# A graph, mixing and routed-FFN kernel: FFN columns taken four node tiles at a time, and the residual of three mixing layers added on TensorE

### What does this kernel compute?

```python
xn = layernorm(x)
# mixing branch, 4 layers, 8 heads, FF = 1024
for i in range(4):
    h = layernorm(x, ln1_g[i], ln1_b[i])
    x = x + linear_attention(h, Wq[i], Wk[i], Wv[i], Wo[i], bo[i])
    h = layernorm(x, ln2_g[i], ln2_b[i])
    x = x + (gelu(h @ W1[i] + b1[i]) @ W2[i] + b2[i])
# graph branch, 50,000 edges
logits = einsum('ehd,ehd->eh', q[dst], k[src]) / sqrt(32)
agg = segment_sum(softmax_over_dst(logits) * v[src], dst)
# after both: x = x + gnn(xn) + mix(xn)
# last FFN: y = gelu_tanh(ln(x) @ w1 + b1) @ w2 + b2, for the top half of the
# nodes by ln(x) @ wr, scaled by that weight, then the residuals
```

### What does the change do?

The FFN takes its tiles in units: one tile, then six units of four (in the last FFN the last unit is three and one). `up` makes one block of 128 hidden features for a whole unit, with 500 columns a matmul; ScalarE applies the gelu to the 500 columns in one instruction; `down` adds that block to all tiles of the unit, two steps later. In mixing layers 0 to 2 TensorE adds `xm` to the result with a matmul by the identity, and ScalarE copies the rows back; in layer 3 VectorE still adds. AHEAD goes from 10 to 11, the ring of normalised rows from 5 to 3 tiles, the hidden results in PSUM from four banks to two, and the results of `down` from two banks to four. `kmx` now lies in `BD`.

```diff
-AHEAD = 10
+AHEAD = 11
+RING = 3
+UNITS = ((0,),) + tuple(tuple(range(i, i + 4)) for i in range(1, NT, 4))
+LAST_UNITS = UNITS[:-1] + (UNITS[-1][:-1], UNITS[-1][-1:])
@@ SBUF and PSUM
-        xh = sb("xh", [P, G, HID])
+        xh = sb("xh", [P, RING, HID])
-        hT = sb("hT", [128, 4, C, P])
-        hg = sb("hg", [128, 2, KC, P])
+        hT = sb("hT", [128, C, 9, P])
+        hg = sb("hg", [128, 3, 4, P])
-        def psY(i):
-            return bank[6 + i % 2][0:P, 0:HID]
+        def psY(units, i):
+            u, j = place_in(units, i)
+            return bank[(6, 4)[u % 2] + j // 2][0:P, j % 2 * HID:(j % 2 + 1) * HID]
+        def psH(n, width):
+            return bank[2 + n % 2][:, 0:width * P].rearrange("p (j n) -> p j n", j=width)
@@ VectorE, mixing layers
                 def fed(i):
-                    v.wait_ge(y_done, L * NT + i + 1)
-                    if L + 1 == LAYERS:
-                        v.wait_ge(x_added, i + 1)
-                    nc.vector.tensor_tensor(xm[:, i, :], psY(i), xm[:, i, :], ALU.add).then_inc(y_free, 1)
+                    v.wait_ge(y_done, L * NT + bank_full(UNITS, i))
+                    v.wait_ge(x_added, i + 1)
+                    nc.vector.tensor_tensor(xm[:, i, :], psY(UNITS, i), xm[:, i, :], ALU.add).then_inc(y_free, 1)
-                        if i:
-                            fed(i - 1)
+                        if i >= 4 and L + 1 == LAYERS:
+                            fed(i - 4)
@@ ScalarE, mixing layers
+            def hidden(n, width, function, bias):
+                act.wait_ge(h_done, n + 1)
+                nc.scalar.activation(hg[:, n % 3, 0:width, :], psH(n, width), function, bias=bias).then_inc(hg_ok, 1)
+                def fed(i):
+                    act.wait_ge(y_done, L * NT + bank_full(UNITS, i))
+                    nc.scalar.activation(xm[:, i, :], psY(UNITS, i), ACT.Copy).then_inc(y_free, 1)
+                for u, unit in enumerate(UNITS):
+                    for k in range(KC):
+                        hidden(step(L, u, k), len(unit), ACT.Gelu, b1_mix[:, L, k:k + 1])
+                        if k % 2 == 0:
+                            if u + 1 < len(UNITS):
+                                turned(("f", L, UNITS[u + 1][k // 2]), gain2, shift2)
+                            continue
+                        if unit[-1] + 1 + (k + 1) // 2 < NT:
+                            f_rows(unit[-1] + 1 + (k + 1) // 2)
+                        if k // 2 < len(unit):
+                            i = unit[k // 2]
+                            if i + AHEAD + 1 < NT:
+                                turned(("q", L, i + AHEAD + 1))
...
+                            if i >= 4 and L + 1 < LAYERS:
+                                fed(i - 4)
+                            edge_weights(EDGES["f", L, i])
@@ TensorE
+            def up(n, u, k, keys):
+                if k == 0:
+                    pe.wait_ge(hT_ready, U[keys[-1]] + 1)
+                if n >= 2:
+                    pe.wait_ge(hg_ok, n - 1)
+                width, first = len(keys), 4 * (u % 2)
+                for c in range(C):
+                    ins = mm(psH(n, width), w_big[:, c, k * 128:(k + 1) * 128], hT[:, c, first:first + width, :], start=(c == 0), stop=(c == C - 1))
                 ins.then_inc(h_done, 1)
+            def down(n, k, layer, units, u):
+                unit = units[u]
+                if k == 0:
+                    for j in range(0, len(unit), 2):
...
+                        mm(bank[b][0:P, 0:w * HID].rearrange("p (j f) -> p j f", j=w), ones_row[0:65, :],
+                           b2_parts[0:65, layer, :].unsqueeze(1).to_broadcast([65, w, HID]), start=True, stop=False)
+                    if layer + 1 < LAYERS:
+                        for i in unit:
+                            mm(psY(units, i), ident[0:P, 0:P], xm[:, i, :], start=False, stop=False)
+                pe.wait_ge(hg_ok, n + 1)
+                for j, i in enumerate(unit):
+                    ins = mm(psY(units, i), hg[:, n % 3, j, :], w_down[:, k, :], start=False,
+                             stop=(k == KC - 1 and (j % 2 == 1 or j == len(unit) - 1)))
...
+                for u, unit in enumerate(UNITS):
+                    for k in range(KC):
+                        up(step(L, u, k), u, k, [("f", L, i) for i in unit])
+                        if k % 2 == 0 and u + 1 < len(UNITS):
+                            i = UNITS[u + 1][k // 2]
+                            turn_rows(w_f(L, i), ("f", L, i))
+                        if k % 2 and k // 2 < len(unit):
+                            i = unit[k // 2] + AHEAD
+                            if i < NT:
+                                attention(i)
+                            if i + 1 < NT:
+                                turn_queries(i + 1)
...
+                        if k >= 2:
+                            down(step(L, u, k - 2), k - 2, L, UNITS, u)
+                    for k in (KC - 2, KC - 1):
+                        down(step(L, u, k), k, L, UNITS, u)
```

More of the change, by code:

```diff
@@ L41 @@
 PARTS = (0, 32, 64)
[L42 removed]
+AHEAD = 11
 EARLY = 3
+RING = 3
+UNITS = ((0,),) + tuple(tuple(range(i, i + 4)) for i in range(1, NT, 4))
+LAST_UNITS = UNITS[:-1] + (UNITS[-1][:-1], UNITS[-1][-1:])
 CHUNKS = (2, 3, 5, 5, 5, 3, 2)
[L46 removed]
+OUT_PARTS = ((0, 5), (5, 10), (10, 15), (15, 20), (20, 24), (24, 25))
 SUMS_FROM = 16
@@ L105, in transposes @@
         add("f", L, 0)
[L106 to L111, removed]
+        for u, unit in enumerate(UNITS):
+            for k in range(KC):
+                if k % 2 == 0 and u + 1 < len(UNITS):
+                    add("f", L, UNITS[u + 1][k // 2])
+                if k % 2 and k // 2 < len(unit) and unit[k // 2] + AHEAD + 1 < NT:
+                    add("q", L, unit[k // 2] + AHEAD + 1)
     for i in range(NT):
@@ L114, in transposes, with place_in, bank_full @@
     return number
+def place_in(units, i):
+    return next((u, unit.index(i)) for u, unit in enumerate(units) if i in unit)
+def bank_full(units, i):
+    u, j = place_in(units, i)
+    return units[u][min(j | 1, len(units[u]) - 1)] + 1
 def gps_kernel(nc, A, out):
@@ L214, in gps_kernel @@
         nr_t = sb("nr_t", [P, NT])
-        kmx = sb("kmx", [P, HID])
+        BD = sb("BD", [128, C, 128])
+        kmx = BD[0:P, :, :].rearrange("p c n -> p (c n)")
         kmx_b = xh[:, 0, :]
@@ L290, in psA, with columns_of, step @@
             return bank[(6, 7, 1)[i % 3] if i < AHEAD else 1][0:P, 0:HID]
-        def psY(i):
-            return bank[6 + i % 2][0:P, 0:HID]
-        def psH(i, half):
-            return bank[2 + 2 * (i % 2) + half][:, 0:4 * P].rearrange("p (k n) -> p k n", k=4)
+        def psY(units, i):
+            u, j = place_in(units, i)
+            return bank[(6, 4)[u % 2] + j // 2][0:P, j % 2 * HID:(j % 2 + 1) * HID]
+        def psH(n, width):
+            return bank[2 + n % 2][:, 0:width * P].rearrange("p (j n) -> p j n", j=width)
+        def columns_of(key):
+            if key[0] == "q":
+                return hT[:, :, key[2] % 4 if key[2] < AHEAD else 8, :]
+            if key[0] in ("f", "r"):
+                u, j = place_in(UNITS if key[0] == "f" else LAST_UNITS, key[-1])
+                return hT[:, :, 4 * (u % 2) + j, :]
+            return hT[:, :, key[-1] % 4, :]
+        def step(L, u, k):
+            return (L * len(UNITS) + u) * KC + k
         def psC(c):
@@ L556, in _ @@
             gathers_behind(EDGES["end",])
-            gp.wait_ge(ctx_done, LAYERS)
+            gp.wait_ge(m_ok, LAYERS)
             gp.iota(iota_row[:, :], pattern=[[1, P]], base=0, channel_multiplier=0, allow_small_or_imprecise_dtypes=True).then_inc(gn, 1)
@@ L895, in between @@
                             attended_stats(i + AHEAD)
-                        if i:
-                            fed(i - 1)
+                        if i >= 4 and L + 1 == LAYERS:
+                            fed(i - 4)
                     edges(EDGES["f", L, i], between)
-                    if i:
-                        fed_stats(i - 1)
+                    if i >= 4:
+                        fed_stats(i - 4)
                     for g in range(EARLY, NG):
@@ L906, in _ @@
                             query_sums(L, g)
-                fed(NT - 1)
-                fed_stats(NT - 1)
+                if L + 1 == LAYERS:
+                    for i in range(NT - 4, NT):
+                        fed(i)
+                for i in range(NT - 4, NT):
+                    fed_stats(i)
             edges(EDGES["end",])
@@ L1084, in turned, with last_in_place @@
             def turned(key, gain=None, shift=None):
-                u = U[key]
-                act.wait_ge(pt_done, u + 1)
+                act.wait_ge(pt_done, U[key] + 1)
+                into = columns_of(key)
                 if gain is None:
-                    nc.scalar.activation(hT[:, u % 4, :, :], psT(key), ACT.Copy).then_inc(hT_ready, 1)
+                    nc.scalar.activation(into, psT(key), ACT.Copy).then_inc(hT_ready, 1)
```

(116 more changed lines are left out.)

1 line of the change is left out of this document (removed).

### Where does the old version spend its time?

How to read it: one execution, slowest core, us unless ns; L and a number is a source line. 1 busy time by engine, 2 the same in 40 slices (tenths; PEclk the granted TensorE clock), 3 DMA queues, 4 the chain that set the end, 5 groups by cost and what they waited for, 6 DMA issues and landing times. The chain is left out here.

```text
span 1826.5 us, 26244 instructions
## 1 busy us (share of the span) xinstructions
PE 1586.9 (87%) x8971; PEld 1300.4 (71%) x8971; DVE 1251.6 (69%) x2790; ACT 1044.7 (57%) x2782; POOL 1174.5 (64%) x882
## 2 busy tenths in 40 slices
PE   5989578999976799997956999978657999589999
PEld 3445368999744699995546999945557999478998
DVE  6337776877787678666976877679746865578623
ACT  2647436666664376665724776666336777259633
POOL 3418876878888768788887778888845877240000
PEclk9989888999997899998988999989878999799999
DMA  7666565556765655568557555685794555320002
GB/s 170 192 176 165 155 153 146 147 151 173 190 169 158 172 130 156 154 175 200 145 148 166 148 159 160 168 202 156 176 195 131 155 152 167 89 53 1 1 1 71
DMA packets 206237, 263.79 MB, mean 144 GB/s; under 512 B 119412, under 2 KB 151918, under 8 KB 206106
## 3 DMA queue, kind: packets, MB, share of 16 engines
q0 software_dynamic: 148128, 164.73, 36.7%
q1 hardware_dynamic: 56370, 95.84, 18.7%
q10 hardware_dynamic: 1608, 1.56, 0.3%
HBM read 190.42 MB, written 70.70 MB: 143 GB/s over the span
## 5 line engine op out<-in xcount | busy, mean ns | idle before, releaser
L519 POOL DMA_INDIRECT KV<-kv_tab,src_i x400 | 550.9, 1377 | 158.2 <-issue 120.0
L512 POOL DMA_INDIRECT QWB<-q_tab,dst_i x400 | 549.3, 1373 | 155.4 <-issue 117.3
L1346 PE MATMUL bank<-hT,w_big 128*128 128x125 f32 x4000 | 476.3, 278 | 0.0
L1346 PEld LDWEIGHTS bank<-hT,w_big 128*128 128x128 f32 x4000 | 466.3, 195 | 0.3
L1355 PE MATMUL bank<-w_down,hg 128*125 128x256 f32 x2000 | 454.1, 380 | 0.0
L1355 PEld LDWEIGHTS bank<-w_down,hg 128*125 128x125 f32 x2000 | 367.2, 188 | 50.8
L1101 ACT ACTIVATE hg<-bank,b_mix 128x125 f32<-128x125 f32 x800 | 226.2, 372 | 69.7 <-PE bank L1346 69.0
L1402 PE MATMUL bank<-w_qkv,hT 128*125 128x512 f32 x400 | 199.5, 623 | 0.0
L1090 ACT ACTIVATE hT<-bank,ln 128x125 f32<-128x125 f32 x200 | 90.1, 451 | 144.9 <-PE bank L1330 140.3
L710 DVE TENSOR_TENSOR QWB<-QWB,KV 125x1280 f32<-125x1280 f32 x80 | 118.8, 1485 | 76.1 <-DMA KV<-kv_tab,src_i 75.0
L754 DVE SCALAR_TENSOR_TENSOR S<-S,same 125x264 f32<-125x264 f32 x320 | 158.7, 496 | 11.3
(11 more groups left out here) (244 smaller groups left out, 2173.1 us busy)
## 6 DMA issues: line engine op xcount, KB each, us to landing
log<-S SPq DMA_DIRECT2D x80, 595.0 KB
QWB<-q_tab,dst_i POOLq DMA_INDIRECT x400, 4.6
KV<-kv_tab,src_i POOLq DMA_INDIRECT x400, 5.4
kv_tab<-kvs SPq DMA_DIRECT2D x5, 1137.5 KB
log<-S SPq DMA_DIRECT2D x80, 69.1 KB
w_big<-in_L_mix_W SPq DMA_DIRECT2D x4, 1024.0 KB, 10.1
w_down<-in_L_mix_W SPq DMA_DIRECT2D x4, 1024.0 KB, 19.2
xm<-in_x SPq DMA_DIRECT2D x5, 560.0 KB
```

The source lines that it names most:

```text
L512: gp.indirect_dma_start(out=Q[:, b % 2, t, :], out_offset=None, in_=q_tab, in_offset=bass.IndirectOffsetOnAxis(ap=dst_i[:, b * T + t:b * T ...
L519: gp.indirect_dma_start(out=KV[:, b % 2, t, :], out_offset=None, in_=kv_tab, in_offset=bass.IndirectOffsetOnAxis(ap=src_i[:, b * T + t:b * ...
L1346: ins = mm(psH(i, half)[:, k, :], w_big[:, c, (4 * half + k) * 128:(4 * half + k + 1) * 128], columns_in[:, c, :], start=(c == 0), stop=(c ...
```

### How long did it take before?

| | value |
|---|---|
| time, median of 3 runs | 1830.39 us (1826.36 to 1831.15) |
| profiled execution: its own time, its span | 1828.56 us, 1826.5 us |
| mean granted clock of TensorE | 0.937 |
| TensorE busy | 1586.9 us, 87% |
| VectorE busy | 1251.6 us, 69% |
| GpSimd busy | 1174.5 us, 64% |
| ScalarE busy | 1044.7 us, 57% |

### What was expected?

TensorE was taken to bound the FFN phases, edge work close behind. Savings of 37 us (`up`) and 10 us (bias), against 34 us for the residual, gather losses and 2 us a transition, were summed to 1821 us, range 1804 to 1839.

### What happened to the run time?

The kernel now needs 4.9% more time.

| | before | after |
|---|---|---|
| time, median | 1830.77 us (1826.36 to 1833.70, 4 runs) | 1919.97 us (1917.11 to 1925.41, 4 runs) |
| ratio | | 1.0493, 95% interval 1.0458 to 1.0527 |
| span of the profiled execution | 1826.5 us | 1915.4 us |
| mean granted clock of TensorE | 0.937 | 0.933 |
| TensorE busy | 1586.9 us | 1623.8 us |

The kernel became 4.9% slower, 89 us. TensorE's busy time grew by 37 us only, and every other engine was busy for less. So the larger part is waiting.

A forecast was written before the change was run, and what follows sets the result against it.

The forecast's parts named there:

- TensorE is the bound in the FFN phases, with no idle time: FFN phases: TensorE has no idle time from 660 to 790 us at full clock, nor from 1700 to 1750 us.
- An `up` of 500 columns costs 0.43 us where four of 125 cost 0.468, 7.5 us off each FFN: `up` matmuls on TensorE: a straight line through two instruction costs gives 7.5 us off each of five FFNs, 37 us in all.
- the bias matmuls: FFNs on TensorE: half as many bias matmuls, 0.275 us each before, may take 2 us off each FFN, 10 us in all.
- The residual costs 11.3 us in each of three layers: Layers 0 to 2 on TensorE: the identity adds 50 instructions of 0.226 us, 11.3 us a layer, 34 us in all.
- The gathers' pace takes back half of layer 3's gain: Layer 3's FFN: TensorE gains 9.5 us, of which the pace of GpSimd's gathers takes back perhaps half.
- The last FFN keeps most of 9.5 us: Last FFN: without gathers it keeps most of its 9.5 us gain, and ScalarE gets relief as one gelu replaces four.
- Copies at each transition cost 2 us: Layer transitions: ScalarE copies a unit's four results before the next layer's first rows, 2 us at each of three transitions.
- The sum: about 9 us less: Whole kernel: all terms together give about 9 us less, 1821 us; chance 0.56 for faster by over 0.3%.
- case for slower: FFN units: two PSUM banks and ScalarE's program-order waits stall TensorE, 28 units, about 1845 us; chance 0.25 for slower by over 0.3%.

### Why was the prediction wrong?

The prediction was 1821 us, 9 us less than before; the time rose by 89 us. The main cause, and the largest part that an experiment isolates, is the order of work on ScalarE. In the changed FFN it takes a tile's edge exponentials behind the gelu of the same step and a few short copies, before VectorE has the logits. In the FFN of layer 2 it stood at them for 39.6 us, where it had stood 5.8. While it stands it makes neither gelus nor copies of transposed columns, and TensorE runs out of work: its idle time in the four mixing FFNs rose from 21.7 to 86.7 us. In layers 0 to 2 most of it, 22.8 of 38.8 us, is at transposes, whose one PSUM bank ScalarE has not emptied; 11.9 us are at an `up` that finds both banks of hidden results full. Moving those exponentials one step later, with all work the same, brought the time from 1920.0 to 1884.2 us, 36 of the 89 us; in the old kernel, moving them half a tile earlier, with nothing else of the change, took it from 1827.9 to 1941.9 us (TensorE then waited at the attention, for the copy of the transposed queries). The Trainium skill, in "PSUM — Partial Sum Buffer", section "Engine vs sequencer instructions", says that ScalarE's queue is strict FIFO. By that rule a gelu whose inputs are ready stays behind a wait for something else, and the trace agrees: the `up` that started at 1105.71 us was through by 1107.6, and its gelu began at 1111.87, behind the wait for the logits and the exponentials.

Point by point:

- "TensorE is the bound in the FFN phases, with no idle time": right for the kernel before. With the residual alone added to it, each FFN of layers 0 to 2 grew by 10.7 to 10.9 us with no idle time.
- "An `up` of 500 columns costs 0.43 us where four of 125 cost 0.468, 7.5 us off each FFN": right in kind, too large. 0.117 us was a group's busy time over its count, which takes in the overlapping tail of the last matmul of each run. By start times it is 32 instructions in 3.57 us (1744.17 to 1747.74 us before), 0.112 each, and after the change four of 500 columns in about 1.67 us, 0.418 each. That saves 5.7 us in 800 instructions. In the last FFN, undisturbed and at full clock, a tile went from 7.36 us to 28.56 / 4 = 7.14 us, everything in between included: 5.5 us in 25 tiles, where the forecast had 9.5 with the bias matmuls. In the run that came closest to the kernel before (1853.7 us: residual on VectorE, exponentials two steps later) TensorE was busy 793.1 us in the four mixing FFNs for 806.9, 3.5 us less in each.
- "The residual costs 11.3 us in each of three layers": right as work (11.9 us of rows, 10.8 us of phase). Added alone to the old kernel it cost 20 us. In the changed kernel it is worth 18 us with the exponentials one step later, and nothing where they were.
- "The gathers' pace takes back half of layer 3's gain": no gain shows. That phase became 28.2 us longer with TensorE busy 205.75 us for 203.80, at a mean granted clock of 0.91 for 0.94. 31.0 us of its idle time is a single stop, where ScalarE waits 29.2 us at an edge half for a store; before, the same store stopped ScalarE for 25.7 us and TensorE for 21.6 only.
- "The last FFN keeps most of 9.5 us": it became 5.6 us longer. TensorE's busy time in it fell by 1.2 us, and its idle time rose by 6.8 us, mostly at the start, where ScalarE takes five row activations and a gelu of 1,280 columns between the first narrow steps; the clock there is 0.97 for 0.99.
- "Copies at each transition cost 2 us": all that lies outside the FFNs became 16.3 us shorter in the changed kernel, so no such loss shows. It shows where VectorE adds the residual four tiles late: with that, TensorE waited 12.6 us more at the three transitions together.
- "The sum: about 9 us less": the terms as they stand do not give that. With 37 and 10 us off, 34 on, half of layer 3's 9.5 taken back and 2 us at each of three transitions, some 2 to 3 us are left, about 1828 us; 9 us come out only without the transitions.

The step that failed is the one that gave the order of the engines no price: the sum has no term for ScalarE's wait at the edge logits, which it put at nothing. The prediction named the right danger, two banks of hidden results and ScalarE waiting in program order for edge logits, as its case for slower. There it had "a microsecond or two in each unit of four", 28 units and 1845 us, but 24 us over the sum is less than one microsecond a unit. The cost is 12 to 14 us of idle time in each of layers 0 to 2, where there was none, and 26 us more in layer 3: 65 us, 2.3 a unit, so in size the words were nearly right and the time made of them was not. TensorE's busy time in these FFNs rose by 34.6 us besides, where the sum had it 4 us lower: 500 columns saved less than forecast, and the mean granted clock fell, from 0.99 to 0.97 in layers 0 to 2 and from 0.94 to 0.91 in layer 3. The trace and the code of before could have shown the difference: ScalarE waited 5.8 us at the logits of a whole FFN phase, and the code of before had TensorE do a tile's attention ahead of the next tile's `up`, and ScalarE make that tile's eight gelus and its copies ahead of the exponentials. In the new order the attention comes behind an `up`, and one gelu, one row and short copies stand ahead of the exponentials. The sum treated look-ahead as unchanged because the work was.

Of the loss, 36 us come back with the exponentials one step later. With that in place, the residual back on VectorE gives 18 us, and yet another step 13; these two were measured only on top of the first. About 26 us remain (1853.7 against 1827.9): 6 in the last FFN, and some 13 at the start of layers 1 to 3, which go with the late additions on VectorE and which the changed kernel does not have. The rest is not settled. Two rivals were not tried by themselves. One is the halving of the banks of hidden results: the waits at an `up` put it at less than the transposes in layers 0 to 2, but the long stop of layer 3 is at a full bank. The other is the one bank for transposed columns, which was there before too; a second bank might have hidden part of the waits. The smaller ring of normalised rows hardly counts: TensorE waited 0.4 us for them in the four mixing FFNs.

### What carries over to other kernels?

Before enlarging a tile, follow one engine that serves two chains in program order and ask, for each wait, how many microseconds of ready work its consumers have at that moment; a busy share cannot tell, and here ScalarE was busy 57% before and 50% after. Where an instruction waits for another engine's answer, issue it behind the work that others will need meanwhile: one step later was worth 36 us, and half a tile earlier cost 114 us. Remove work from an engine only after showing that it sets the time: the same additions, 23 to 25 us of TensorE's busy time, were worth nothing with the waits and 18 us with most of them gone.

### What did the runs show of the hardware?

- One change of ScalarE's table took 1.28 us, and the next instruction started 0.01 to 0.02 us after it (1109.01 and 1110.31 us in the timeline). The Trainium skill, in "ScalarE: Activation LUTs", section "What ACT_TABLE_LOAD costs", gives 1283 ns for the load and about 1380 ns of drain on top. The trace agrees with the load and shows no drain: the activation ahead of the first load began at 1108.75 and took 0.26 us, and the load started at 1109.01. The measurement decides here.
- One gelu of 500 columns took 0.68 us, where four of 125 columns took 0.37 to 0.38 us each. The gelus of the four mixing FFNs went from 226.2 to 141.6 us of ScalarE's time, to no use, since it was not the bound.
- TensorE's mean granted clock was lower in FFN phases in which it idled longer: 0.99 in layers 0 to 2 before, with no idle time, 0.97 after the change, with 12 to 14 us idle in each, and 0.95 in layer 2 of the old kernel with the exponentials earlier, with 20 us idle. The phase with the exponentials one step later, 2.5 us idle, has 0.99. Idle time alone does not fix it: with the residual back on VectorE, 20.7 us idle in layer 0 went with 0.95, and 20.3 us in layer 2 with 0.97.
